# Queries turned by VectorE blocks and transfers, and statistics on ScalarE, in the first attention of a four-stage kernel

## What was changed

In the first attention:

- The queries are no longer transposed by TensorE and copied by ScalarE. VectorE transposes them in blocks of 32 x 32 (`turn_blocks`), and eight transfers per half element put the blocks in place (`move_queries`); the key weights' columns are stored in a matching order.
- The output bias, an eighth of it per head, is added to the scaled product `mt` on GpSimd (`add_bias`). ScalarE copies the output out of PSUM and takes the squares with accumulated sums (`copy_out`, `square_out`); before, VectorE added the bias, squared and summed.
- The row sums, squares and the normalization of X move from VectorE to ScalarE (`row_sums`, `norm_x`).
- Loops over the elements are unrolled.

The context statistics, which VectorE took in the first attention, are taken by ScalarE in the first feed-forward stage, for which the context is loaded once more (`load_ctx`, `ctx_sums`). A copy of two columns in `updated_stats` becomes a two-operand instruction. The feed-forward weights' load is split in two at the end of the first attention.

```diff
@@ updated_stats
-    dve.tensor_copy(mv[:, b, :], two).then_inc(S["row_kept"], 1)
+    dve.scalar_tensor_tensor(mv[:, b, :], two, 1.0, two, ALU.mult, ALU.max).then_inc(S["row_kept"], 1)
@@ xattn0
+        def row_sums(act, b, junk):
+            act.wait_ge(x_loaded[b], 16)
...
+            act.activation(junk, X[:, b, :], ACT.Copy, accum_out=st[:, 0:1]).then_inc(S["in_sum"], 1)
...
+            act.activation(junk, X[:, b, :], ACT.Square, bias=st[:, 1:2], accum_out=st[:, 2:3]).then_inc(
+                S["in_square"], 1)
...
+        def norm_x(act, b):
...
+            act.activation(xn[:], X[:, b, :], ACT.Identity, bias=st[:, 5:6], scale=st[:, 4:5]).then_inc(S["xn_done"], 1)
@@ xattn0, the start, ScalarE
-                row_roots(act, 0)
+                row_sums(act, 0, first_junk[:])
+                row_root(act, 0)
                 act.wait_ge(b_done, 1)
                 act.activation(by_parity(bvo[:]), b_rows, ACT.Copy).then_inc(head_done, 1)
-                row_roots(act, 1)
+                row_sums(act, 1, first_junk[:])
+                row_root(act, 1)
+                norm_x(act, 0)
@@ xattn0, SyncE
+            def move_queries(b, half):
+                sp.wait_ge(S["q_blocks"], 4 * b + 2 * half + 2)
+                wait(sp, S["out_mm"], 4 * (b - 1) + 2 * half + 2)
+                for g in range(4):
+                    for s in range(2):
+                        sp.dma_start(qt[64 * s:64 * s + 64, half, g].rearrange("p j n -> p (j n)"),
+                                     qb[half][32 * g:32 * g + 32, 2 * s:2 * s + 2].rearrange("p a j t n -> p (a j t n)")
+                                     ).then_inc(q_landed[half], 16)
...
+            for b in range(NB):
+                if b:
+                    load_ctx(b)
+                    move_queries(b - 1, 1)
+                move_queries(b, 0)
@@ xattn0, GpSimd
+            def add_bias(b):
+                pool.wait_ge(S["m_diag"], 2 * b + 2)
+                pool.tensor_tensor(mt[:], mt[:], bo_row[:].unsqueeze(1).broadcast_to([P, HT, P]), ALU.add).then_inc(
+                    S["m_biased"], 1)
@@ xattn0, TensorE
-            def turn_queries(b, u):
-                wait(pe, S["q_norm"], 4 * b + u + 1)
-                turn(turn_ps, lambda i: qs[:, u % 2, i // 4, (i % 4) * P:(i % 4 + 1) * P]).then_inc(S["q_turned"], 1)
...
+                if g == 0:
+                    pe.wait_ge(q_landed[half], 128 * (b + 1))
...
-                    if i >= 1:
-                        wait(pe, S["kt_copied"], 4 * b + i)
-                        turn_queries(b, i - 1)
@@ xattn0, ScalarE
-            def copy_queries(b, u):
...
+            def square_out(b, half):
...
+                for t in range(4 * half, 4 * half + 4):
+                    act.activation(junk[:, t * P:(t + 1) * P], ot[:, t, :], ACT.Square,
+                                   accum_out=ss[:, t:t + 1]).then_inc(S["o_ss"], 1)
...
                 for i in range(4):
                     if i >= 1:
                         copy_keys(b, i - 1)
                     exp_keys(b, i)
-                    if i < 3:
-                        exp_queries(b, i)
-                    if i >= 1:
-                        copy_queries(b, i - 1)
-                    if i == 3:
-                        exp_queries(b, i)
-                if not last:
+                    exp_queries(b, i)
+                    if i == 1 and b >= 1:
+                        copy_out(b - 1, 0)
+                    if i == 1 and b + 2 < NB:
...
+                        row_sums(act, b + 2, junk)
+                    if i == 2 and b >= 1:
+                        square_out(b - 1, 0)
+                    if i == 2 and b + 1 < NB:
+                        norm_x(act, b + 1)
+                    if i == 3 and b >= 1:
+                        copy_out(b - 1, 1)
+                if b + 1 < NB:
                     heads(b + 1)
                 copy_keys(b, 3)
+                if b >= 1:
+                    square_out(b - 1, 1)
@@ xattn0, VectorE
+            def turn_blocks(b, u):
+                half, n = u // 2, u % 2
+                dve.wait_ge(S["q_norm"], 4 * b + u + 1)
+                wait(dve, q_landed[half], 128 * b)
+                for t in range(2):
+                    mm = dve.transpose(qb[half][:, :, :, 2 * n + t].rearrange("p a j n -> p j a n"),
+                                       qs[:, n, t].rearrange("p (j a n) -> p j a n", j=HT, a=4))
+                mm.then_inc(S["q_blocks"], 1)
...
-                    if i == 1 and not last:
-                        norm_x(dve, b + 1)
-                    if i == 2:
-                        for h in range(2):
-                            dve.bn_stats(c6[:, 6 * h:6 * h + 6], cx[:, 512 * h:512 * h + 512]).then_inc(
-                                S["ctx_stats"], 1)
-                    if i == 3:
-                        dve.bn_aggr(c2[:], c6[:]).then_inc(S["ctx_aggr"], 1)
-                        if prev:
-                            add_bias(b - 1, 0)
+                    if i >= 1:
+                        turn_blocks(b, i - 1)
+                    elif b >= 1:
+                        turn_blocks(b - 1, 3)
                     sum_queries(b, i)
-                wait(dve, S["ctx_aggr"], b + 1)
-                dve.tensor_copy(cmv[:, b, :], c2[:]).then_inc(S["ctx_kept"], 1)
-                if prev:
-                    add_bias(b - 1, 1)
...
-                if prev:
-                    square(b - 1)
-                if ahead:
-                    row_variances(dve, b + 2)
...
-                if prev:
-                    row_lengths(b - 1)
@@ the first feed-forward stage, ScalarE
+            def ctx_sums(j):
...
+                act.activation(at, at, ACT.Copy, accum_out=sums[:, 0:1]).then_inc(AS["c_sum"], 1)
...
+                act.activation(at, at, ACT.Square, bias=sums[:, 1:2], accum_out=sums[:, 2:3]).then_inc(AS["c_square"], 1)
...
+            for b in range(2, NB):
+                landed_head(b, b % 2)
+                if layer == 0:
+                    for j in {2: (0,), 3: (1, 2), NB - 1: (NB - 2, NB - 1)}.get(b, (b - 1,)):
+                        ctx_sums(j)
```

More of the change, by code:

```diff
@@ L102, in xattn0 @@
         S = {n: sem(n) for n in names.split()}
+        q_landed = S["q_landed0"], S["q_landed1"]
         x_loaded = [sem(f"x_loaded{b}") for b in range(NB)]
[L107 to L112, removed]
-            for h in range(2):
[L114 to L134, removed]
+        flat = lambda ap: ap.rearrange("p a n -> p (a n)")
@@ new lines, in xattn0 @@
+        first_junk, eps = over(nc, "a_first_junk", [P, N], F32, env["stage_at"] + 28 * N), sb("eps", [P, 1])
+        ins = sb("ins", [P, 2, 6])
+        def row_sums(act, b, junk):
+            act.wait_ge(x_loaded[b], 16)
+            st = ins[:, b % 2]
+            wait(act, S["xn_done"], b - 1)
+            wait(act, S["in_shift"], b - 1)
+            act.activation(junk, X[:, b, :], ACT.Copy, accum_out=st[:, 0:1]).then_inc(S["in_sum"], 1)
+            act.wait_ge(S["in_sum"], b + 1)
+            act.activation(st[:, 1:2], st[:, 0:1], ACT.Copy, scale=-1.0 / N).then_inc(S["in_mean"], 1)
+            act.wait_ge(S["in_mean"], b + 1)
+            act.activation(junk, X[:, b, :], ACT.Square, bias=st[:, 1:2], accum_out=st[:, 2:3]).then_inc(
+                S["in_square"], 1)
@@ new lines, in row_root, with row_scale @@
+        def row_root(act, b):
+            if b == 0:
+                act.wait_ge(S["eps_set"], 1)
+            act.wait_ge(S["in_square"], b + 1)
+            st = ins[:, b % 2]
+            act.activation(st[:, 3:4], st[:, 2:3], ACT.Sqrt, bias=eps[:], scale=1.0 / N).then_inc(S["in_root"], 1)
+        def row_scale(dve, b):
+            st = ins[:, b % 2]
+            dve.wait_ge(S["in_root"], b + 1)
+            dve.reciprocal(st[:, 4:5], st[:, 3:4]).then_inc(S["in_scale"], 1)
+            dve.wait_ge(S["in_scale"], b + 1)
+            dve.scalar_tensor_tensor(st[:, 5:6], st[:, 1:2], 1.0, st[:, 4:5], ALU.mult, ALU.mult).then_inc(
+                S["in_shift"], 1)
@@ L137, in xattn0 @@
+        def norm_x(act, b):
+            st = ins[:, b % 2]
+            act.wait_ge(S["in_shift"], b + 1)
+            wait(act, S["x_tail"], b)
+            act.activation(xn[:], X[:, b, :], ACT.Identity, bias=st[:, 5:6], scale=st[:, 4:5]).then_inc(S["xn_done"], 1)
         with ExitStack() as w:
@@ L236, in xattn0 @@
         lora_slots = (work_ps[0], work_ps[1])
-        qt = sb("qt", [P, 4, 2, HT, P])
+        q_tile = [P, 4, HT, 4, 32]
+        qb = [over(nc, "a_qb0", q_tile, F32, env["stage_at"] + 24 * N), sb("qb1", q_tile)]
+        qt = sb("qt", [P, 2, 4, HT, P])
         gt, mt = sb("gt", [P, HID]), sb("mt", [P, HT, P])
@@ L240, in xattn0, with load_ctx @@
         qmax, qsum, qrec = (sb(n, [P, 4, 2, HEADS]) for n in ("qmax", "qsum", "qrec"))
-        ot, osq, ot2 = sb("ot", [P, NT, P]), sb("osq", [P, NT, P]), sb("ot2", [P, NT, P])
+        ot, ot2 = sb("ot", [P, NT, P]), sb("ot2", [P, NT, P])
+        junk = flat(ot2[:])
```

(202 more changed lines are left out.)

203 lines of the change are left out of this document (93 added, 110 removed).

## The computation

```python
def _L0_xattn_ref(q, k, v, Wq, Wk, Wv, Wo, bo, g):   # q = layernorm(x), k = v = ctx; 8 heads of 64
    qh = einsum('bcn,oc->bon', q, Wq).reshape(b, 8, 64, -1)      # likewise kh, vh
    qh = softmax(qh, axis=-2) * SCALE                            # over the 64 of a head
    kh = softmax(kh, axis=-1)                                    # over the 1024 columns
    context = einsum('bhdn,bhen->bhde', kh, vh)
    out = einsum('bhde,bhdn->bhen', context, qh).reshape(b, 512, -1)
    out = einsum('bcn,oc->bon', out, Wo) + bo[None, :, None]
    norm = maximum(sqrt(sum(out * out, axis=1, keepdims=True)), 1e-12)
    return out / norm * g * sqrt(128)

x = x + tanh(g_xattn[0]) * _L0_xattn_ref(layernorm(x), ctx, ctx, ...)
x = x + tanh(g_ffn[0]) * _L0_ffn_ref(layernorm(x), ...)      # 1024 x 1024 weights + low-rank update
x = x + tanh(g_xattn[1]) * _L1_xattn_ref(layernorm(x), ctx, ctx, ctx, ...)   # uses instance_norm(ctx)
x = x + tanh(g_ffn[1]) * _L1_ffn_ref(layernorm(x), ...)
```

## Where the time went without the edit

| what | before |
| --- | --- |
| median of three runs | 1765.59 us (1764.57 to 1768.12) |
| the profiled execution, its time and its span | 1766.18 us, 1764.1 us |
| TensorE (PE) busy in the span | 1662.0 us, 94% |
| VectorE (DVE) | 1336.8 us, 76% |
| ScalarE (ACT) | 934.3 us, 53% |
| GpSimd (POOL) | 772.5 us, 44% |
| 45 to 357 us of the span: PE / DVE / ACT / POOL busy | 300.71 / 273.20 / 187.85 / 116.24 of 312.00 us |
| granted TensorE clock there | 0.99 |

### One profiled run, no edit

The page is one execution under the profiler, slowest core; times in us unless marked ns, Lnnn a source line. Parts: engine busy times, 40 slices in busy tenths (PEclk is TensorE's granted clock), DMA queues, the critical chain, the costliest instruction groups (busy, mean ns, idle before and its releaser), DMA issues. The chain is left out here.

```text
span 1764.1 us, 26900 instructions
## 1 busy us (share of the span) xinstructions
PE 1662.0 (94%) x10027; PEld 1446.6 (82%) x10027; DVE 1336.8 (76%) x1738; ACT 934.3 (53%) x1223; POOL 772.5 (44%) x395
## 2 busy tenths in 40 slices
PE   5999999999999979999989999999999999789999
PEld 4788888878888867788779998988999999677887
DVE  4789999989999855777576887787887787666553
ACT  4565656555656632100277777777777777441000
POOL 2343333343333320000077888888778777710000
PEclk9999999999999989999999999999999999989999
DMA  7000000000000111222156666666666666703332
GB/s 282 25 13 12 12 12 12 24 12 12 12 12 12 39 70 36 48 48 48 36 119 132 140 157 137 148 142 134 133 147 151 134 135 147 226 26 96 95 95 71
DMA packets 123968, 147.27 MB, mean 83 GB/s; under 512 B 19056, under 2 KB 110320, under 8 KB 123888
## 3 DMA queue, kind: packets, MB, share of 16 engines
q1 hardware_dynamic: 123888, 146.21, 33.7%
HBM read 55.93 MB, written 8.45 MB: 36 GB/s over the span
## 5 line engine op out<-in xcount | busy, mean ns | idle before, releaser
L1268 POOL TENSOR_TENSOR x_pt_l<-x_pt_land,x_pt_h 128x1024 fp32r<-128x1024 f32 x128 | 304.9, 2405 | 123.6 <-ACT x_pt_h L1448 123.6
L1332 PE MATMUL acc<-x_pt_h,x_v_h 128*128 128x256 f32 x1024 | 291.3, 284 | 0.9 <-POOL x_v_l L1263 0.6
L1332 PE MATMUL acc<-x_pt_h,x_v_l 128*128 128x256 f32 x1024 | 291.6, 285 | 0.0
L1332 PE MATMUL acc<-x_pt_l,x_v_h 128*128 128x256 f32 x1024 | 290.9, 284 | 0.0
L297 POOL TENSOR_TENSOR a_qs<-a_qs,a_qrec 128x1024 f32<-128x1024 f32 x64 | 121.8, 1903 | 228.0 <-DVE a_qrec L556 228.0
L1332 PEld LDWEIGHTS acc<-x_pt_h,x_v_h 128*128 128x128 f32 x1024 | 194.3, 190 | 4.1 <-POOL x_v_l L1263 1.1
L1332 PEld LDWEIGHTS acc<-x_pt_l,x_v_h 128*128 128x128 f32 x1024 | 193.8, 189 | 2.6
L1332 PEld LDWEIGHTS acc<-x_pt_h,x_v_l 128*128 128x128 f32 x1024 | 194.2, 190 | 0.0
L1448 ACT ACTIVATE x_pt_h<-x_pt_land 128x1024 fp32r<-128x1024 f32 x128 | 128.3, 1050 | 82.8 <-PE acc L1332 62.0
L1527 DVE TENSOR_REDUCE x_smax<-work 128x1 f32<-128x1024 f32 x128 | 153.5, 1219 | 16.9 <-PE work L41 12.7
L1533 DVE STREAM_TRANSPOSE x_p<-x_p 128x1024 f32<-128x1024 f32 x128 | 156.5, 1238 | 9.8 <-ACT x_p L1441 2.8
(11 more groups left out here) (264 smaller groups left out, 4340.6 us busy)
## 6 DMA issues: line engine op xcount, KB each, us to landing
x_pt_land<-x_p SPq DMA_DIRECT2D x256, 256.0 KB, 4.9
f_lands<-f_blocks SPq DMA_DIRECT2D x112, 128.0 KB, 2.7
stage<-in_ctx SPq DMA_DIRECT2D x17, 512.0 KB, 3.5
X<-in_x SPq DMA_DIRECT2D x16, 512.0 KB, 11.3
w_rows<-in_L_ffn_W SPq DMA_DIRECT2D x16, 512.0 KB, 7.0
x_kn_f<-in_ctx SPq DMA_DIRECT2D x16, 512.0 KB, 6.3
x_rcp_all<-sums SPq DMA_DIRECT2D x64, 128.0 KB, 4.0
out<-X SPq DMA_DIRECT2D x16, 512.0 KB, 2.6
```

Of the source, the lines that this page charges most:

```text
L1268: pool.tensor_tensor(pt_l[h % 3][:, t], pt_land[h % 3][:, t], f32(pt_h[h % 2][:, t]), ALU.subtract).then_inc(S["pt_tail"], 1)
L1332: mm = pe.matmul(out, w[:, k, e, :], moving(x, k), start=k == 0 and e == 0 and n == 0, stop=k == NT - 1 and e == 1 and n == 2)
```

## A guess before measuring

VectorE was taken to set the first attention's pace, TensorE close behind. Per element 2.7 us saved, less transpose and stalls, nets 1.1, 18 us on 16 elements; 1765.6 - 18 + 3 = 1750 us, range 1734 to 1768.

## Timing with the edit

Change in run time: -0.74%.

The changed kernel takes 1752.9 us (median of four runs, 1750.88 to 1755.79) against 1766.21 us before: ratio 0.9926, interval 0.9908 to 0.9943, 13.3 us less. The profiled execution took 1753.44 us with a span of 1751.7 us, 12.4 us under that of before.

A forecast was written before the change was run, and what follows sets the result against it.

The forecast's parts named there:

- a shorter chain at an element's end: First attention: VectorE's wait from keys' last maximum to scaled product is shortened twice, 2.7 us per element in sum.
- VectorE's lateness: Element's end: scaled product waits behind VectorE's 1.19 us sum of squares; with that work on ScalarE another 1.5 us goes.
- The end of the chain: First attention, element's end: earlier key transposes (1.2 us) and earlier scaled product (1.5 us), 2.7 us less per element.
- The last key transposes: Element's end, TensorE: without ScalarE's copy of turned queries they could begin about 1.2 us earlier.
- The cost on VectorE: First attention, per element: three block transposes for about nothing, the fourth about 1.25 us, some 0.3 us for stalls.
- A lighter TensorE gains nothing: First attention: leaving TensorE 1 us lighter per iteration gains nothing where VectorE is the limit.
- The transfers have an iteration or more to land: First attention: transfers of the turned queries have an iteration or more to land.
- 1.1 and 18: First attention: net gain of 1.1 us per element, 18 us on 16 elements.
- The start: Kernel's start: loses about 3 us, as the first normalization waits for the second input's statistics on ScalarE.
- the context statistics in the first feed-forward stage: First feed-forward stage: context statistics fall on an idle ScalarE, with no time added in the sum.
- The way to slower: First attention: fuller ScalarE hands each element's exponentials over 2 us late in sum; about 1783 us, slower at 0.15.

## Afterwards

### Why the prediction was right, and where its terms were off

**The direction and most of the size were right: 1750 us were forecast, 1752.9 measured, against 1766.21 before.** The main cause of the gain is the one named, a shorter chain at an element's end: from the last keys' maximum to the scaled product it took 15.12 us before and 12.59 in the changed kernel. One of its two parts is shown by itself, VectorE's lateness. Before, the scaled product began 1.54 us after TensorE had its product ready, because VectorE was still at statistics; in the changed kernel it is 0.04. With only that lateness taken away from the kernel before (two instructions of two columns replaced), elements fell from 37.89 to 36.90 us and the kernel to 1756.97 us, against 1767.3 beside it: 10.3 us of gain from two lines, where the whole change gave 13.3, and 10.4 when it was timed again (1753.81 against 1764.18). From the first scaled product to the last, 565.06 us before, the two lines save 12.05 (553.01) and the change 13.65 (551.41). The changed kernel with the lateness put back was not run.

**The lateness had a smaller cure than the one forecast.** The forecast blamed the 1.19 us sum of squares that stood just ahead of the scaled product, and with that work on ScalarE the lateness did go. But VectorE works in order, and ahead of the squares stood two copies of two columns, 1.94 and 1.88 us, each held until GpSimd's running operation ended. With them gone and the squares, the sums and the bias still on VectorE, VectorE waited 0.79 us for TensorE. So moving squares and sums to ScalarE was not needed for this term; whether it would have been enough by itself, with the copies kept, was not run. Nor is the lateness worth the 1.5 us that the forecast counted in full: with the two copies replaced the end is 1.50 us shorter, but an element only 0.99, as the next maxima then wait 0.40 and 0.26 us for TensorE's products.

**The end of the chain: 2.7 us less were forecast.** It measured 15.12 us before, 12.59 in the changed kernel and 12.15 with the context loaded early: 2.53 and 2.97 less. The lateness gives 1.50 of it (13.62 with the copies replaced). The last key transposes began 2.87 us after the end of the keys' maximum before and 1.43 in the changed kernel, 1.44 earlier, where 1.2 was forecast. With TensorE turning the queries again it is 2.63, so 1.20 of this goes with the copy of turned queries, as the forecast had it.

**The cost on VectorE: 1.25 us for the fourth block transpose and 0.3 for stalls were forecast, 1.5 measured, but made up otherwise.** From the first keys' maximum to the last it grew by 0.80 us. The fourth transpose, behind the residual update, made the step from the first maximum to the second 1.12 us longer (6.01 to 7.13); the other three went in for nothing, as forecast, and the step from the third to the fourth even fell from 6.31 to 6.00. VectorE waited 43.2 us for ScalarE's exponentials before and 0.8 after, from 40 to 690 us. From the scaled product to the first maximum it grew by 0.71 us, which the forecast did not have. Of this 0.51 came with the two copies alone replaced (4.48 to 4.99), where the maxima wait for TensorE's products: that part of the lateness had been hidden behind TensorE. The 0.89 us shift instruction in this place cost about 0.3: moving it away gave that back here and lost as much where it went, and the time stayed the same (1756.05 us, ratio 0.9937).

**"A lighter TensorE gains nothing" was not tested by itself.** With VectorE no longer late and TensorE still turning the queries, elements stood at 36.90 us; without the turns, and with the load early, they take 36.43, 0.47 us less. These two kernels differ in more than TensorE's load: the end is 1.47 us shorter, chiefly by the earlier key transposes, and VectorE's part 1.00 longer. From the last key transposes to the value product it is 8.75 us with the turns on TensorE and 8.70 without, so on this chain the lighter TensorE gained next to nothing. The 0.31 us that went from the step between the third and the fourth maximum can be TensorE's or ScalarE's; no run separates them.

**"The transfers have an iteration or more to land" was true of the transfers and missed what stands behind them.** TensorE's waits from 60 to 640 us hold none for turned queries. But the next context's load is issued by the same SyncE, in order, behind sixteen transfers; from the first one's issue to the end of the last one's 16.95 us pass, waits included. It landed up to 2.9 us late for ScalarE, 29.0 us over 14 elements. Issued early, it makes the elements even at 36.43 us and the kernel 1747.6 us, where the changed kernel takes 1753.81 on that chip. This is the term that the forecast lacked. The loop gained 0.91 us an element, 13.65 us over its 15 spacings, and not 1.1 and 18; with the load early it gained 20.05 us, 1.34 an element, more than forecast.

**The start: a loss of 3 us was forecast; the traces leave it open.** In the profiled pair the first context transposes began at 20.47 us, before at 18.13, but the first scaled product came at 62.5 us, before at 62.7. The other traces vary by more than this difference: in five with the changed start the first scaled product came at 62.1 to 65.6 us (64.0 in the mean; 65.6 in the changed kernel's second run), in three with the old start at 59.7 to 62.7 (61.6). A loss of 2.5 us in the means lies within that spread. In the profiled pair errors of 4 us in the loop and 3 us at the start went opposite ways; that 1750 lay so near is luck in this. The end of the stage and what follows lost 0.7 and 0.8 us, which no experiment looked into; the context statistics in the first feed-forward stage, put at no cost, brought ScalarE from 47.8 to 91.2 us busy of the 235 from 665 to 900 us.

**The way to slower, a ScalarE too full, did not come about here, but it is near.** With the queries turned by TensorE and copied by ScalarE again, and the statistics left on ScalarE, VectorE waited up to 2.6 us for single exponentials and the kernel took 1768.49 us against 1767.3: nothing was left of the gain. Moving the turns takes those copies off ScalarE and so makes the room for the statistics; what it would gain with the statistics left on VectorE was not run.

### What to carry to other kernels

Before moving work between engines, look in the late engine's timeline for small instructions with long times: here replacing two instructions on two columns saved 10.3 us, where the whole rearrangement saved 13.3 and, timed again, 10.4. When transfers are added to a queue that issues in order, list what else that queue issues and when it is needed; the load behind them can lose what they gain. Split one element of a steady loop into its chain's parts, for each kernel, and a term that hides in the total shows itself.

### What was not expected of the hardware

A small VectorE instruction can last until GpSimd's running one ends. In the kernel before, the two copies of two columns took 1.94 and 1.88 us and ended as GpSimd's operations ended; the second of them took 0.17 us behind the loop, where GpSimd was idle. The change's replacement for that one, an instruction with two inputs in SBUF, took 0.85 us in the loop, where it began inside a GpSimd operation that ended at 387.28 and itself ended at 387.29; behind the loop, at 639.19, it took 0.16. A reduction over an axis of length one took 0.10 and 0.16 us while GpSimd was running. GpSimd pays as well: with the copies replaced, the squares (two inputs in SBUF) took 2.18 us where they had taken 1.21, and GpSimd's operation beside them 3.35 us where it had taken 2.36.

The Trainium skill, "SBUF — State Buffer", section "Who interferes with whom", says that GpSimd and VectorE share one pair of ports, that a copy or an instruction with two SBUF inputs can be held for the whole of a GpSimd instruction, and that a reduction never is on trn2. By that rule the replacement in the change was a half measure and the reduction the right one; the traces agree, with 1.9, 0.85 and 0.10 us.
